# Deformable convolution after attention: box rows sent out tile by tile, products loaded by two transfers, QK and V chunks in turn

## What was changed

The box rows are laid out by channel tile (channel tile, block, channel in place of block, channel). SyncE issues all of them: those of the first two channel tiles as soon as they are split, while the offset convolution still runs, the third tile of quarters 0 and 1 before the positions, and the third tile of quarters 2 and 3 after the first unit's spread. There are 24 transfers of box rows in place of 12, of 4 KB and 2 KB a partition in place of 6 KB, and ACT issues none. The parts of XT are ordered high, low, high by high, high, low, to high, high, low by high, low, high, and the DRAM scratch of products has the part outside, so that one transfer loads the first 64 rows of T and a second the other 32 (three of 32 rows before). In the turn, QK chunks alternate with V chunks on TensorE, ACT and DVE, and the last two V chunks come before the first sampling, not after it. V halves 3 and 4 no longer stand ahead of the first hats on DVE.

```diff
...
@@ -413,7 +414,7 @@
         PLF = PL[:, :, :].rearrange("p a n -> p (a n)")
         HXB = PLF[:, 0:2 * HX_COLS].bitcast(fp32)
         XBF = XB[:, :, :, :].rearrange("p a t n -> p (a t n)")
-        XTN = XBF.rearrange("p (a j c) -> p a j c", a=2, j=BLOCKS)
+        XTN = XBF.rearrange("p (a t j c) -> p a t j c", a=2, t=CT, j=BLOCKS)
         X1H = X1[:, :, :].rearrange("p t n -> p (t n)").bitcast(fp16)
         XT = [X1H[:, 0:BLOCKS * CH], X1H[:, BLOCKS * CH:2 * BLOCKS * CH],
               PLF[:, 2 * HX_COLS:2 * HX_COLS + BLOCKS * CH], XT3[:, :]]
@@ -611,11 +612,11 @@
             at = a.offset + ROW_LEAD - ROW_LOADED_FROM + lo * HW + first_column(u, 0, reach)
             return bass.AP(a.tensor, at, [list(a.ap[0]), [HW, hi - lo], [1, width(reach)]])
 
-        def box_rows(q, part):
-            return XT[q][part * BOX_PIX:(part + 1) * BOX_PIX, :]
-
-        def transposed_rows(q, a):
-            return XTN[q * BOX_PIX:(q + 1) * BOX_PIX, a, :, :].rearrange("p j c -> p (j c)")
+        def box_rows(q, part, t, end):
+            return XT[q][part * BOX_PIX:(part + 1) * BOX_PIX, t * PIX:end * PIX]
+
+        def transposed_rows(q, a, t, end):
+            return XTN[q * BOX_PIX:(q + 1) * BOX_PIX, a, t:end, :, :].rearrange("p t j c -> p (t j c)")
 
         def in_rows(a, reach):
             return a.rearrange("p (y x) -> p y x", x=width(reach))
@@ -723,22 +724,29 @@
                 sp.wait_ge(py_used, units_0 + u)
                 row(PY, tap, py_in)
 
-            def boxes_out(quarters):
+            def boxes_out(quarters, t, end):
 
                 for q in quarters:
-                    for part, a in ((0, 0), (1, 1), (2, 0)):
-                        sp.dma_start(box_rows(q, part), transposed_rows(q, a)).then_inc(xt_in[q], 16)
+                    for part, a in enumerate((0, 0, 1)):
+                        sp.dma_start(box_rows(q, part, t, end), transposed_rows(q, a, t, end)).then_inc(xt_in[q], 16)
 
             def rows_of_taps(b, final):
 
                 units_0, out_0 = sp.snap(b * UNITS), sp.snap(b * 32)
                 m_0 = sp.snap(b * PER_M)
+                sp.wait_ge(xt_low, b * 16 + 8)
+                boxes_out((2, 3), 0, 2)
                 sp.wait_ge(x1_out, b * 16 + 16)
+                boxes_out((0,), 0, 2)
+                sp.wait_ge(xn_ready, b * 3 + 3)
+                boxes_out((1,), 0, 2)
                 sp.wait_ge(xt_low, b * 16 + 16)
-                boxes_out(range(2))
+                boxes_out((0, 1), 2, CT)
                 positions_out(b, 0)
                 for u in range(UNITS):
                     spread(units_0, out_0, u)
+                    if u == 0:
+                        boxes_out((2, 3), 2, CT)
                     if u == 1:
                         positions_out(b, 1)
                     if not final and u in ROWS_AFTER:
@@ -1025,7 +1033,7 @@
                 for t in range(CT):
                     act.wait_ge(xt_full, b * CT + t + 1)
                     for k in range(2):
-                        act.activation(XTN[:, 0, 4 * k:4 * k + 4, t * 128:(t + 1) * 128],
+                        act.activation(XTN[:, 0, t, 4 * k:4 * k + 4, :],
                                        R6[:, t % 2 * 2 + k, :].rearrange("p (j c) -> p j c", j=4),
                                        ACT.Copy).then_inc(xt_high, 1)
                 tap_sec = tap_counts(act, b, final)
@@ -1038,11 +1046,6 @@
                 act.activation(MSK, chunk(sec, ("comb",))[0:BOTH, :], ACT.Tanh, bias=CBIAS[0:BOTH, 1:2],
                                scale=0.5).then_inc(act_read, 1)
                 act.wait_ge(act_read, sec.at(("comb",), "A"))
-                act.wait_ge(xt_low, b * 16 + 16)
-                for q in (2, 3):
-                    for part, a in ((0, 0), (1, 1), (2, 0)):
-                        act.dma_start(box_rows(q, part), transposed_rows(q, a)).then_inc(xt_in[q], 16)
-
                 def v_halves(n):
 
                     act.wait_ge(v_full, b * QT + n + 1)
@@ -1106,18 +1109,17 @@
 
                         n, cols = number(u, c, reach), made(u, reach)[c][1]
                         act.wait_ge(m_low, m_0 + (n + 1) * weight(reach))
-                        act.dma_start(m_d[n % T_RING, :, :, 0:cols],
+                        act.dma_start(m_d[n % T_RING, :, :, 0:cols].rearrange("a p n -> p a n"),
                                       MHL[:, n % T_RING, :, 0:cols]).then_inc(m_stored, 16 * weight(reach))
 
                     def load_boxes(u, c):
 
                         n, cols = number(u, c, reach), made(u, reach)[c][1]
                         act.wait_ge(m_stored, stored_0 + (n + 1) * 16 * weight(reach))
-                        for part, a in enumerate((0, 0, 1)):
-                            at = m_d.offset + (n % T_RING * PART * 2 + a) * M_COLS
-                            act.dma_start(T[n % T_RING][part * BOX_PIX:(part + 1) * BOX_PIX, :]
-                                          .rearrange("p (g n) -> p g n", g=BOX_X)[:, :, 0:cols],
-                                          bass.AP(m_d.tensor, at, [[BOX_X * 2 * M_COLS, BOX_PIX], [2 * M_COLS, BOX_X], [1, cols]])
+                        at = m_d.offset + n % T_RING * 2 * PART * M_COLS
+                        for row, rows in ((0, 2 * BOX_PIX), (2 * BOX_PIX, BOX_PIX)):
+                            act.dma_start(T[n % T_RING][row:row + rows, :].rearrange("p (g n) -> p g n", g=BOX_X)[:, :, 0:cols],
+                                          bass.AP(m_d.tensor, at, [[BOX_X * M_COLS, rows], [M_COLS, BOX_X], [1, cols]])
                                           ).then_inc(t_in[n % T_RING], 16 * weight(reach))
 
                     fills = list(TURN_FILL) if not final else []
@@ -1134,36 +1136,38 @@
 
                     def boxes_landed():
                         for q in range(PER_BLOCK):
-                            act.wait_ge(xt_in[q], b * 48 + 48)
-
-                    if not final:
-                        v_halves(3)
+                            act.wait_ge(xt_in[q], b * 96 + 96)
+
+                    def v_in_turn(n):
+                        if not final:
+                            v_halves(n)
+
                     hats_x(0)
-                    if not final:
-                        v_halves(4)
+                    next_fill()
+                    v_in_turn(3)
+                    next_fill()
                     m_halves(0, 0)
-                    next_fill()
+                    if reach == NEAR_OFF:
+                        hats_x(1)
+                    v_in_turn(4)
                     store_m(0, 0)
                     next_fill()
+                    boxes_landed()
+                    load_boxes(0, 0)
+                    v_in_turn(5)
+                    v_in_turn(6)
                     if reach == NEAR_OFF:
-                        hats_x(1)
-                        boxes_landed()
-                        load_boxes(0, 0)
+                        m_halves(1, 0)
                         next_fill()
-                        next_fill()
-                        m_halves(1, 0)
                         hats_x(2)
                         store_m(1, 0)
-                        if not final:
-                            v_halves(5)
+                        v_in_turn(7)
                         sample_high(0)
                         load_boxes(1, 0)
                         hats_y(2)
                     else:
-                        boxes_landed()
-                        load_boxes(0, 0)
                         next_fill()
-                        next_fill()
+                        v_in_turn(7)
                         m_halves(0, 1)
                         store_m(0, 1)
                         load_boxes(0, 1)
...
@@ -1192,8 +1194,6 @@
                         for k, name in enumerate(beside(u, not final)):
                             if name[0] == "qk":
                                 read_chunk(name, sec, b + 1)
-                            if u == 0:
-                                v_halves(6 + k)
                             if name == QK[-1] and more:
                                 act.dma_start(XR.rearrange("p t n -> p (t n)"),
                                               x[bass.ds(b + 2, 1), :, :].rearrange("a p n -> (a p) n")).then_inc(xa_in, 16)
@@ -1427,9 +1427,9 @@
 
                     for k in range(2):
                         dve.wait_ge(xt_high, b * 2 * CT + 2 * t + k + 1)
-                        dve.tensor_tensor(XTN[:, 1, 4 * k:4 * k + 4, t * 128:(t + 1) * 128],
+                        dve.tensor_tensor(XTN[:, 1, t, 4 * k:4 * k + 4, :],
                                           R6[:, t % 2 * 2 + k, :].rearrange("p (j c) -> p j c", j=4),
-                                          XTN[:, 0, 4 * k:4 * k + 4, t * 128:(t + 1) * 128],
+                                          XTN[:, 0, t, 4 * k:4 * k + 4, :],
                                           ALU.subtract).then_inc(xt_low, 4 if t == 2 else 2)
 
                 for t in range(2):
```

(42 more changed lines are left out.)

## The program it belongs to

```python
x = x + _L0_conv_ref(_gn(x), ...)   # attention: 8 heads of 48 over 1024 pixels
x = x + _L1_conv_ref(_gn(x), ...)   # deformable 3x3 convolution, batch norm, gelu

def _L1_conv_ref(x, ...):           # x is (8, 384, 32, 32)
    max_off = float(min(h, w) // 4)                      # 8
    offset = jnp.clip(_conv(x, off_w, off_b), -max_off, max_off)
    mask = 2.0 * jax.nn.sigmoid(_conv(x, mask_w, mask_b))
    y = _deform_conv(x, offset, mask, proj_w, proj_b)    # four corners a tap, weighted bilinearly
    mean = y.mean(axis=(0, 2, 3))
    var = y.var(axis=(0, 2, 3))
    ...
    return jax.nn.gelu(yn, approximate=False)
```

## Where the time went without the edit

| | |
|---|---|
| median of 3 runs | 3180.2 us (3178.88 to 3182.82) |
| profiled execution: its time, its span | 3188.09 us, 3185.7 us |
| PE matmul busy | 2871.0 us (90%) |
| PE weight load busy | 1676.5 us (53%) |
| DVE busy | 2099.7 us (66%) |
| ACT busy | 1602.6 us (50%) |
| GpSimd busy | 906.8 us (28%) |
| chain that ended last | PE 46%, issue 18%, POOL 16%, DMA 7%, DVE 5%, ACT 4% |

### One profiled run, no edit

How to read it: one execution, slowest core, us unless ns; L and a number is a source line. 1 busy time by engine, 2 the same in 40 slices (tenths; PEclk the granted TensorE clock), 3 DMA queues, 4 the chain that set the end, 5 groups by cost and what they waited for, 6 DMA issues and landing times.

```text
span 3185.7 us, 80246 instructions
## 1 busy us (share of the span) xinstructions
PE 2871.0 (90%) x32858; PEld 1676.5 (53%) x32858; DVE 2099.7 (66%) x3547; ACT 1602.6 (50%) x2732; POOL 906.8 (28%) x633
## 2 busy tenths in 40 slices
PE   5898999989999899998999899998999989995693
PEld 2454555545555455555555455554555555562461
DVE  5775577756776577855777567775677657774234
ACT  4363554735455453744537355464546545372454
POOL 0351113611154111721127111361116311171120
PEclk9899999999999999999999999999999999997796
DMA  4003661045510563125520365105641056304768
GB/s 144 21 2 84 155 145 62 2 130 147 126 43 22 153 144 86 43 65 156 139 87 3 105 152 133 56 2 139 154 110 43 24 146 142 93 23 147 201 161 328
DMA packets 176190, 327.84 MB, mean 103 GB/s; under 512 B 21036, under 2 KB 101036, under 8 KB 168960
## 3 DMA queue, kind: packets, MB, share of 16 engines
q1 hardware_dynamic: 73456, 173.46, 22.1%
q10 hardware_dynamic: 100704, 135.89, 14.2%
q0 software_dynamic: 1584, 12.58, 0.9%
HBM read 227.58 MB, written 75.27 MB: 95 GB/s over the span
## 4 chain that ended last, share of the span: by engine, by line
PE 46%; issue 18%; POOL 16%; DMA 7%; DVE 5%; ACT 4%; ACTq 2%; SPq 1%; POOLq 0%; DVEq 0%
PE R L1852 19%; POOL PL L815 14%; PE R L1828 9%; PE G L1647 5%; PE G L1614 4%; DMA hats_scratch<-MHL 3%; PE R L1692 3%; PE R L1769 2%; ACTq L1118 1%; DVE MXP L1313 1%; DMA positions_scratch<-XP 1%; DMA P<-positions_scratch 1%; SPq L730 1%; DVE M L1496 1%; PE R L1710 1%
## 5 line engine op out<-in xcount | busy, mean ns | idle before, releaser
L1852 PE MATMUL R<-P,WALL 128*128 128x512 f16 x3888 | 938.1, 379 | 7.4 <-issue 7.4
L1313 DVE TENSOR_REDUCE MXP<-G 128x1 f32<-128x512 f32 x997 | 657.7, 685 | 315.8 <-PE G L1647 312.8
L815 POOL TENSOR_TENSOR PL<-P 128x1024 f16<-128x1024 f32 x263 | 604.8, 2306 | 550.7 <-ACT P L994 549.1
L994 ACT ACTIVATE P<-R 128x1024 f32<-128x1024 f32 x512 | 519.8, 1023 | 226.7 <-PE R L1692 226.4
L1852 PEld LDWEIGHTS R<-P,WALL 128*128 128x128 f16 x3888 | 369.9, 97 | 428.8 <-issue 9.3
L1385 DVE TENSOR_TENSOR PL<-P 128x1024 f16<-128x1024 f32 x249 | 461.9, 1860 | 90.9 <-ACT P L994 90.4
L839 POOL TENSOR_TENSOR MHL<-M,MHL 128x504 f16<-128x504 f32 (+1 forms) x144 | 168.3, 1169 | 1195.4 <-ACT MHL L1102 1195.4
L1692 PE MATMUL R<-QK 48*128 48x512 f16 (+1 forms) x3072 | 429.7, 386 | 21.8 <-ACT P L994 12.2
L1710 PEld LDWEIGHTS R<-VS,P 128*128 128x128 bf16 x4096 | 323.5, 97 | 187.5 <-issue 127.0
L1647 PE MATMUL G<-QK,QZ 112*128 112x512 f16 x997 | 383.2, 390 | 33.1 <-DVE QK L1301 17.6
L1710 PE MATMUL R<-VS,P 128*128 128x49 f16 x4096 | 373.7, 186 | 10.0 <-DVE PL L1385 7.5
(11 more groups left out here) (150 smaller groups left out, 3049.2 us busy)
## 6 DMA issues: line engine op xcount, KB each, us to landing
P<-positions_scratch SPq DMA_DIRECT2D x288, 256.0 KB, 4.3
PM<-positions_scratch SPq DMA_DIRECT2D x144, 256.0 KB, 4.8
XB<-hats_scratch ACTq DMA_DIRECT2D x144, 133.0 KB
XB<-hats_scratch ACTq DMA_DIRECT2D x144, 129.5 KB
XB<-hats_scratch ACTq DMA_DIRECT2D x144, 126.0 KB
hats_scratch<-MHL ACTq DMA_DIRECT2D x48, 266.0 KB
hats_scratch<-MHL ACTq DMA_DIRECT2D x48, 259.0 KB
X<-x SPq DMA_DIRECT2D x8, 1536.0 KB, 7.7
```

The source lines that it names most:

```text
L815: pool.tensor_tensor(PL[:, s % P_BUFS, :], P32[:, s % P_BUFS, :], high_view(s), ALU.subtract).then_inc(p_low_pool, 1)
L994: act.activation(P32[:, s % P_BUFS, :], ST[s % 2], ACT.Exp, scale=SCALE).then_inc(p_exp, 1)
L1313: dve.reduce_max(MXP[:, name[1] % 2, n // 2, n % 2:n % 2 + 1], chunk(sec, name)[:, :], AX.X).then_inc(dve_read, 1)
L1852: last = pe.matmul(R6[:, CT + ct, :], WALL[:, w:w + 128], PHL[:, u % 2, part // 2, t, :], start=(u % TAPS == 0 and n < CT), stop=(u % TAPS ...
```

## Timing with the edit

The edit saved 1.2% of the run time.

The changed kernel takes 3143.98 us (median of 4 runs, 3142.71 to 3144.92) against 3181.51 us (median of 4, 3178.88 to 3191.0) of the kernel before: a ratio of 0.988, 95% interval 0.986 to 0.9901. That is 37.5 us by the medians. The profiled span went from 3185.7 to 3140.6 us.

The account below looks back on a forecast made before the run. TensorE was taken to bound the running units, so gains lay in the turn's path from box rows to load: about 2.7 us a turn, 7 turns, less in the last, 20 us in sum; 3160 us, 8 in 10 between 3134 and 3184.

Parts of the forecast that it names:

- the box rows' two effects on the positions cancel: In the turn: rows sent earlier empty the DMA engines, but SyncE's 18 issues may delay the positions 1 us; taken to cancel.
- the two-transfer load is mostly off the path once the units run: In the units, TensorE busy 40.00 of 40 us: one ACT issue of about 0.7 us saved a unit, mostly off the path.
- it saves 0.7 us for unit 0 and again for unit 1: In the turn: load issued in two parts, not three (which take 2.10 us), saving 0.7 us for each of units 0 and 1.
- 1.3 us come from V halves out of the way of DVE's hats: In the turn: DVE no longer waits for V halves before the first hats, gaining about 1.3 us.
- the box issues ahead of unit 1's spread hold the first store: In the turn: six more box issues ahead of unit 1's spread may hold ACT before the first store, losing 0.5 to 1 us.
- unit 1 gains 1 us from V chunks 6 and 7 ahead of it: In the turn: unit 1 meets ACT and DVE without V chunks 6 and 7, gaining some 1 us.
- alternating the chunks gives nothing by itself: In the turn: alternation closes TensorE's 4.90 us QK-bank gap, but it waits as long for the products, so no gain by itself.
- The strongest counter case: SyncE's small box issues hold positions and unit 1's spread 3 us or more; about 3195 us; slower by over 0.2%: 0.14.

## Review

### Why the forecast was right in time and wrong in most of its terms

The main cause of the measured 1.2% is two things of about the same size. One is the box rows: with their change alone the kernel took 3158.77 us against 3177.02 us, a ratio of 0.9928 (0.9907 to 0.9949). About half of this (ratio 0.9965) comes with ACT no longer sending rows beside the positions. The other is one DMA issue of some 0.65 us less on ACT in each of 18 units of an image, which TensorE feels mostly in the first two units and in the tenth: alone 0.9939 (0.9919 to 0.9959). The two without the new order of chunks gave 0.9865 (0.9842 to 0.9887), about their sum, and the new order alone gave 1.0 (0.999 to 1.0009).

The forecast was 3160 us, from 2.7 us a turn; measured were 3144 us, and 5.3 us a turn (mean of seven turns in the traces) and 3.5 us in the last image. That 3144 us lies in the range of 3134 to 3184 us owes something to luck: the range was wide enough to hold the unchanged kernel too, the gain was nearly twice the one forecast, and terms that were too small and terms that did not arrive partly made up for each other. Point by point:

- **That the box rows' two effects on the positions cancel: wrong, and the largest miss.** It was foreseen that SyncE's longer queue of issues would hold the positions by 1 us, and it held them by 1.5 us (5.2 us behind the offset convolution in place of 3.6 us). What was undersized was the other side. From the positions' issue to the first hats it had been 9.5 us and became 5.5 us, so the hats start 2.4 us earlier. With only quarters 2 and 3 of the box rows moved from ACT to SyncE, behind the first spread, and the positions issued as late as before, the hats also started 2.3 us earlier and the kernel gained 0.35% (ratio 0.9965, 0.9955 to 0.9975). So for the start of the hats the cost was the box rows that ACT issued beside the positions. Sending two thirds of the rows during the offset convolution buys nothing more there: it shortens the positions' round trip by another 1.7 us and lets them leave 1.7 us later, and these two do cancel. The Trainium skill, "DMA: Bandwidth & Descriptors", section "Issuing engines are not separate DMA queues", says that transfers issued from several engines run on the same DMA engines and interleave. This case agrees: ACT's box rows lengthened SyncE's positions from 3.5 to 4.4 us and the spread behind them from 3.6 to 5.1 us (kernel with the two quarters held back, kernel before).
- **Why the whole change of the rows is better still** (3158.8 us against 3168.6 us with the two quarters held back) is shown only in part. Over seven turns the two traces are within 0.4 us a turn, and 6.4 us lie in the last image, whose turn also loads 10 MB of x1 of the other images. The last of these loads lands at 44.4 us in the kernel before, where they stand behind ACT's box rows, at 43.5 us with the two quarters (1.2 MB) sent among them, and at 37.4 us with the rows sent early and 0.4 MB left; the first load of products leaves at 45.4, 45.5 and 39.5 us. The three traces with rows sent early have a last image of 207.5 to 210.5 us, the five others of 213.5 to 216.5 us. No run changed the last image by itself, and 4.0 us of the 10.8 us between the two spans lie ahead of the first turn, where the change does nothing, so the share of this cause stays open.
- **That the two-transfer load is mostly off the path once the units run: wrong.** The share of busy time (40.00 us in 40 us) was read from a stretch without the unit that waits. That unit is the tenth: TensorE may not convolve the second half of the image before ACT has read the sums of the first, and ACT comes to it behind its issues. In one image TensorE waited 1.08 us there, and 0.21 us when ACT's issues took 1.22 us in place of 1.89 us. From the fifth convolution to the end it is 1.1 us less an image with two transfers, and not less (138.1 us against 137.9 us) with the new layout and three.
- **That it saves 0.7 us for unit 0 and again for unit 1: right in sum, shared out otherwise.** Against three transfers in the same layout, two bring the first sampling 1.2 us earlier and the second 1.5 us in all; 0.9 us of it is left at the first convolution. 0.7 us is the issue time (2.0 us to 1.3 us); the rest of the 1.2 us was not isolated.
- **That 1.3 us come from V halves out of the way of DVE's hats: half of it came, and was lost again.** With the order alone the y hats started 0.6 us earlier and the store left 0.6 us earlier, but the load left 0.7 us later than before, because the store then took 4.3 us in place of 3.0 us to the issue of its load. In that order the next unit's positions are fetched right ahead of the store, and their packets run beside those of the store, which take 2.1 us in place of 0.9 us (mean of seven turns). The changed kernel pays this too: 4.7 us from store to load, against 2.6 us when only the order is put back. The forecast had no term for it.
- **That the box issues ahead of unit 1's spread hold the first store: did not happen.** In the changed kernel the store is issued at 1412.03 us, right when GpSimd has split the products (1410.86 and 1.14 us). From the y hats to the store it is 5.6 us on average, as before (5.5 us). This term, 0.5 to 1 us, was a loss that was not there.
- **That unit 1 gains 1 us from V chunks 6 and 7 ahead of it: given back.** With the order alone the second sampling comes 1.7 us closer behind the first, and the first convolution starts 0.3 us earlier only, behind a wait of 4.57 us for QK operands.
- **That alternating the chunks gives nothing by itself: right in the time.** TensorE's work in the turn is the same, and what ends the turn is the chain positions, hats, products, store and load. The gap for a QK bank did not close as foreseen, though: with the order alone it is 4.09 us in place of 4.90 us, and what grew are the waits behind the first sampling, not the one for the first products (0.40 us in place of 4.09 us).

The strongest counter case, positions and unit 1's spread held by SyncE's small issues until the kernel is slower, was the right place to look and the wrong sign: the positions left 1.5 us later, and what follows them took 4 us less.

On the clock: TensorE's busy time fell from 2871.0 to 2853.6 us with the same 32858 matmuls. Of it 137.7 us before and 107.2 us after were at the lower of the two granted levels, 1.2 GHz. In the turn looked at, 15.3 to 30.3 us behind the offset convolution, the granted clock was 0.77 before, where TensorE was busy 6.37 of 15 us, and is 1.00 after, though it is 0.76 in the 11 us from there on. With the order alone busy time fell as well, to 2859.5 us (119.8 us of it at the lower level), and the time did not, so this is not a gain on top of the two causes.

### What to carry to other kernels

Where a short chain of small dependent transfers (positions out, spread back) ends a stage, look for bulk transfers that another engine issues at the same moment. Here, holding half of them back behind the chain brought its end as far forward as sending two thirds of all ahead of it (2.3 us each), since the many issues ahead of the chain cost what the emptier queues gave; look also at what else runs where they are moved to, as in the last image here. An issue on an engine that also computes costs that engine its time once a unit, and the kernel wherever another engine waits for it: here mostly in three of 18 units. So merging transfers by a layout of the scratch that makes the rows of two parts neighbours can pay even where the data stay the same. Filling a gap of TensorE with other work gives nothing while the chain that ends the stage keeps its length; read the waits behind the gap too, since here they grew by what the gap lost, and ask what the new order sends beside the chain's own transfers.

### What the runs showed that was not expected

- A 36 KB transfer of positions to DRAM had its successor issued 3.5 us behind it with box rows only in the queue of the same engine, 4.4 us with box rows of a second engine beside them, and 1.9 us with most box rows already sent.
- Busy time of TensorE can fall by 11.5 us (2871.0 to 2859.5 us, the order alone) with no change in the time: it was busy 137.7 us at the lower clock before and 119.8 us in this order, and waited instead.
- The same 96 rows of products in two transfers are issued in 1.2 to 1.3 us, in three in 1.8 to 2.0 us (means over turns and units): some 0.6 us each, whether a transfer has 32 or 64 rows.
- A store of products whose packets take 0.9 us alone took 2.1 us with fetches of positions from another engine's queue beside it.
